# A graph layer on one core: x loaded once for its classes and for the copy of x + be in HBM, and a new order in the set-up

## The diff under test

x is loaded once, by classes. VectorE adds be to a class and writes the sum with features innermost into one of five buffers of 1,024 rows in wide_hot; the head and the rest are made from that buffer, and SyncE stores its rows from there to x_be, 13 stores (the last class in two) instead of five. A sum into a used buffer waits for the rest and the store of the class five before it. The load of a class waits for the sum, no longer for the rest, of the class two before. The rests of a group's classes are made one group later, the tables start at group 3 of turn 0 instead of group 2, and the turned blocks and the masks are made one group later. In the set-up the edge attributes of the first three groups are loaded ahead of dst, and the row sum of group 0 comes ahead of VectorE's work on dst.

```diff
--- before.py
+++ after.py
@@ -80,10 +80,7 @@
 assert PER_TURN == TURN + 1 and DOUBLE == TURN - 1 and TAIL_TILES == NEAR_TILES[0] == TG - 1
 assert FAR_TURN == 2 and len(TABLES) == 5
 CLASSES_AT = [(0, 2), (2, 4), (4, 6), (6, 8), (8, 10), (10, NCLASSES)]
-XB_PARTS = 5
-XB_P = 125
-XB_ROWS = N // (XB_P * XB_PARTS)
-assert XB_P * XB_PARTS * XB_ROWS == N and XB_PARTS == TURN - 1
+XB_BUFFERS = 5
 
 WIN = 64
 GWIN = 448
@@ -144,14 +141,13 @@
         block_table = sb("block_table", [P, 2, len(TABLES), P], BF16)
         identity = sb("identity", [P, P], BF16)
         src_rows = spare[:, 0:P * TG].bitcast(I32).rearrange("p (e t) -> p e t", t=TG)
-        xb_part = [spare[0:XB_P, P * TG + i * XB_ROWS * D:P * TG + (i + 1) * XB_ROWS * D] for i in range(2)]
+        xb = [spare[:, P * TG + i * CX:P * TG + (i + 1) * CX].rearrange("p (b f) -> p b f", f=D)
+              for i in range(XB_BUFFERS)]
         far_mask = sb("far_mask", [P, NFAR_ALL, CB], BF16)
         far_picked = spare[:, 0:D * CB].rearrange("p (f b) -> p f b", b=CB)
 
         far_keys = nc.dram_tensor("far_keys", (NFAR_ALL, P), I32, kind="Internal").ap()
         x_be = nc.dram_tensor("x_be", (N, D), F32, kind="Internal").ap()
-        x_be_parts = x_be.rearrange("(p i r) f -> i p (r f)", p=XB_P, i=XB_PARTS)
-        x_raw_parts = x.rearrange("(p i r) f -> i p (r f)", p=XB_P, i=XB_PARTS)
 
         const = sb("const", [P, 3 + GWIN + NG + NCLASSES])
         unit = const[:, 0:3]
@@ -202,8 +198,7 @@
         far_loaded, src_rows_loaded, keys_stored = sem("far_loaded"), sem("src_rows_loaded"), sem("keys_stored")
         class_loaded = [sem("class_loaded0"), sem("class_loaded1")]
         class_added = sem("class_added")
-        raw_loaded, be_added, x_be_stored = (
-            [sem("raw_loaded0"), sem("raw_loaded1")], sem("be_added"), [sem("x_be_stored0"), sem("x_be_stored1")])
+        x_be_stored = [sem(f"x_be_stored{i}") for i in range(XB_BUFFERS)]
         first_loaded = sem("first_loaded")
         hT_loaded, const_loaded = [sem("hT_loaded0"), sem("hT_loaded1")], sem("const_loaded")
         index_loaded = [sem(f"index_loaded{s}") for s in range(SLOTS)]
@@ -450,27 +445,31 @@
 
             return NFAR + (turn - FAR_TURN) if t == TG - 2 else TURN * (turn - FAR_TURN) + q
 
-        def sp_load_raw(sp, i):
-
-            if i >= 2:
-                sp.wait_ge(x_be_stored[i % 2], 16 * (i // 2))
-            sp.dma_start(xb_part[i % 2], x_raw_parts[i]).then_inc(raw_loaded[i % 2], 16)
-
-        def dve_add_be(dve, i):
-
-            dve.wait_ge(raw_loaded[i % 2], 16 * (i // 2 + 1))
-            part = xb_part[i % 2].rearrange("p (r f) -> p r f", f=D)
-            nc.vector.tensor_tensor(part, part, be_all[0:XB_P].unsqueeze(1).to_broadcast((XB_P, XB_ROWS, D)),
-                                    ALU.add).then_inc(be_added, 1)
-
-        def sp_store_x_be(sp, i):
-
-            sp.wait_ge(be_added, i + 1)
-            sp.dma_start(x_be_parts[i], xb_part[i % 2]).then_inc(x_be_stored[i % 2], 16)
+        def last_rows(b):
+            return min(P, N - FULL * CLASS - b * P)
+
+        def stores_of(k):
+            return LAST_BLOCKS if k == FULL else 1
+
+        def stored_by(k):
+
+            return 16 * sum(stores_of(j) for j in range(k % XB_BUFFERS, k + 1, XB_BUFFERS))
+
+        def sp_store_x_be(sp, k):
+
+            sp.wait_ge(class_added, k + 1)
+            done = x_be_stored[k % XB_BUFFERS]
+            if k < FULL:
+                to = x_be[k * CLASS:(k + 1) * CLASS].rearrange("(b p) f -> p b f", p=P)
+                sp.dma_start(to, xb[k % XB_BUFFERS]).then_inc(done, 16)
+            else:
+                for b in range(LAST_BLOCKS):
+                    first, n = FULL * CLASS + b * P, last_rows(b)
+                    sp.dma_start(x_be[first:first + n], xb[k % XB_BUFFERS][0:n, b, :]).then_inc(done, 16)
 
         def act_load_class(act, k):
             if k >= 2:
-                act.wait_ge(rest_made, k - 1)
+                act.wait_ge(class_added, k - 1)
             act.dma_start(x_class[:, k % 2, :], x_classes[k]).then_inc(class_loaded[k % 2], 16)
 
         def class_blocks(ap, blocks_of):
@@ -480,25 +479,28 @@
 
             if k == FULL:
                 return class_blocks(x_last[:], LAST)[:, :, 0:LAST_BLOCKS]
-            return x_parts[:, 0, k * CX:(k + 1) * CX]
+            return class_blocks(x_parts[:, 0, k * CX:(k + 1) * CX], CB)
 
         def rest_of(k):
 
             if k == FULL:
                 return class_blocks(x_last[:], LAST)[:, :, LAST_BLOCKS:LAST]
-            return x_parts[:, 1, k * CX:(k + 1) * CX]
+            return class_blocks(x_parts[:, 1, k * CX:(k + 1) * CX], CB)
 
         def class_of(k):
 
-            whole = x_class[:, k % 2, :]
-            return class_blocks(whole, CB)[:, :, 0:LAST_BLOCKS] if k == FULL else whole
+            by_feature = xb[k % XB_BUFFERS].rearrange("p b f -> p f b")
+            return by_feature[:, :, 0:LAST_BLOCKS] if k == FULL else by_feature
 
         def dve_class_add(dve, k):
 
             dve.wait_ge(class_loaded[k % 2], 16 * (k // 2 + 1))
-            whole = class_blocks(x_class[:, k % 2, :], CB)
-            nc.vector.tensor_tensor(whole, whole, be_all[:].unsqueeze(2).to_broadcast((P, D, CB)),
-                                    ALU.add).then_inc(class_added, 1)
+            if k >= XB_BUFFERS:
+                dve.wait_ge(rest_made, k - XB_BUFFERS + 1)
+                dve.wait_ge(x_be_stored[k % XB_BUFFERS], stored_by(k - XB_BUFFERS))
+            nc.vector.tensor_tensor(xb[k % XB_BUFFERS].rearrange("p b f -> p f b"),
+                                    class_blocks(x_class[:, k % 2, :], CB),
+                                    be_all[:].unsqueeze(2).to_broadcast((P, D, CB)), ALU.add).then_inc(class_added, 1)
 
         def act_head(act, k):
 
@@ -649,27 +651,22 @@
                 for half in range(2):
                     sp.dma_start(W1_wide[half * D:(half + 1) * D, 0:D], W1).then_inc(diag_loaded, 16)
                 sp.dma_start(const[:], consts).then_inc(const_loaded, 16)
-                sp.dma_start(rel[:], dst).then_inc(dst_loaded, 16)
                 for s in range(SLOTS):
                     sp.dma_start(edge[:, s, :], edges[s]).then_inc(edge_loaded[s], 16)
+                sp.dma_start(rel[:], dst).then_inc(dst_loaded, 16)
 
                 sp_edge(sp, 0, SLOTS)
                 for q in range(SLOTS, TURN):
                     sp_index(sp, 0, q, far=False)
                     sp_edge(sp, *at(0, q, 1))
                 with sp.If(windowed(sp)):
-                    sp_src_rows(sp, 0)
-                    sp_load_raw(sp, 0)
-                    sp_load_raw(sp, 1)
                     for q in range(TURN):
-                        if q < 4:
-                            sp_src_rows(sp, q + 1)
-                        if q == 4:
+                        for k in range(*CLASSES_AT[q]):
+                            sp_store_x_be(sp, k)
+                        if q < len(TABLES):
+                            sp_src_rows(sp, q)
+                        else:
                             sp_store_keys(sp)
-                        if q < XB_PARTS:
-                            sp_store_x_be(sp, q)
-                        if q + 2 < XB_PARTS:
-                            sp_load_raw(sp, q + 2)
                         sp_index(sp, 1, q, far=False)
                         sp_edge(sp, *at(1, q, 1))
                     sp_far(sp, FAR_TURN, 0, TG - 1)
@@ -709,8 +706,8 @@
                     with pool.Fori(1, FAR_TURN) as turn:
                         for q in range(TURN):
                             pool_group(pool, turn, q, far=False)
-                    for i in range(2):
-                        pool.wait_ge(x_be_stored[i], 16 * len(range(i, XB_PARTS, 2)))
+                    for k in range(NCLASSES - XB_BUFFERS, NCLASSES):
+                        pool.wait_ge(x_be_stored[k % XB_BUFFERS], stored_by(k))
                     with pool.Fori(FAR_TURN, TURNS) as turn:
                         for q in range(TURN):
                             pool_group(pool, turn, q, far=True)
@@ -860,7 +857,7 @@
                     for turn in range(FAR_TURN):
                         for q in range(TURN):
                             group(turn, q)
-                            if turn == 1 and q == 1:
+                            if turn == 1 and q == 2:
                                 pe_turn_blocks(pe)
                     with pe.Fori(FAR_TURN, TURNS_PER_CHUNK) as turn:
                         for q in range(TURN):
@@ -933,6 +930,7 @@
                 nc.vector.tensor_scalar(identity[:], numbers[:, 0:P], class_node[:, 0:1], None, ALU.is_equal).then_inc(identity_made, 1)
                 then(nc.vector.tensor_copy(class_nodes, class_node))
 
+                dve_rows(dve, 0, 0, far=False)
                 dve.wait_ge(base_spread, 1)
                 dve.wait_ge(dst_loaded, 16)
                 base = ps_node[:, 0:NG]
@@ -949,7 +947,7 @@
```

(24 more changed lines are left out.)

## The computation

```python
msg = relu(x[src] + edge_attr @ We + be)
aggr = segment_sum(msg, dst, num_segments=N)
h = (1 + eps_gin) * x + aggr
h = relu(h @ W1 + b1) @ W2 + b2
h = where(h >= 0, h, 0.2 * h)
out = layernorm(x + layernorm(h) * gamma + beta)
```

## The kernel as it stood

| | before |
|---|---|
| time, median of 3 | 3544.81 us (3542.68 to 3544.86) |
| profiled execution: its own time / span | 3541.99 us / 3540.1 us |
| PE busy | 3319.8 us (94%) |
| VectorE (DVE) busy | 2180.4 us (62%) |
| GpSimd (POOL) busy | 2634.2 us (74%) |
| ScalarE (ACT) busy | 342.0 us (10%) |
| PE busy, 0 to 160 us in steps of 20 us | 2.84, 6.62, 6.74, 4.49, 3.36, 3.37, 8.42, 5.23 us |
| PE busy, 160 to 180 us | 18.37 us |
| chain that ended last, by engine | PE 48%, DMA 16%, POOL 11%, DVE 11%, issue 11% |

### Profiler output for the unedited kernel

How to read it: one execution, slowest core, us unless ns; L and a number is a source line. 1 busy time by engine, 2 the same in 40 slices (tenths; PEclk the granted TensorE clock), 3 DMA queues, 4 the chain that set the end, 5 groups by cost and what they waited for, 6 DMA issues and landing times.

```text
span 3540.1 us, 61849 instructions
## 1 busy us (share of the span) xinstructions
PE 3319.8 (94%) x19713; PEld 2646.7 (75%) x19713; DVE 2180.4 (62%) x2869; ACT 342.0 (10%) x526; POOL 2634.2 (74%) x2772
## 2 busy tenths in 40 slices
PE   2499999999999999999999999999999999999997
PEld 1277777777777777777777777777777777777775
DVE  5455656656666666666656656556556556666655
ACT  1001101001001001001001001001011011011001
POOL 5677777777777777777777777777777777777775
PEclk6699999999999999999999999999999999999998
DMA  5322222222222222222222222222222222222221
GB/s 165 101 51 52 54 53 51 55 52 51 55 52 53 53 52 55 50 51 57 51 51 57 51 51 54 52 55 51 53 55 53 51 55 53 50 53 54 51 54 41
DMA packets 280328, 199.46 MB, mean 56 GB/s; under 512 B 118394, under 2 KB 232257, under 8 KB 280042
## 3 DMA queue, kind: packets, MB, share of 16 engines
q0 software_dynamic: 88576, 90.88, 12.1%
q1 hardware_dynamic: 184984, 95.03, 10.3%
q10 hardware_dynamic: 6738, 13.16, 1.3%
HBM read 192.16 MB, written 6.64 MB: 56 GB/s over the span
## 4 chain that ended last, share of the span: by engine, by line
PE 48%; DMA 16%; POOL 11%; DVE 11%; issue 11%; DVEq 2%; SPq 1%; ACT 0%; POOLq 0%; ACTq 0%
PE far_x L583 38%; POOL rows L248 11%; DMA rows<-x_be,index 7%; DMA index<-src_groups 6%; PE pre L291 6%; PE win L313 3%; DVE wide_hot L593 3%; DVE far_hot L571 2%; DVE msg L303 2%; PE far_x L585 1%; DVEq L334 1%; DMA x_be<-wide_hot 1%; PE ps_node L355 1%; DMA wide_hot<-x_rows 1%; DVE y L405 0%
## 5 line engine op out<-in xcount | busy, mean ns | idle before, releaser
L248 POOL DMA_INDIRECT rows<-x_be,index x2672 | 2535.5, 949 | 814.4 <-issue 767.8
L583 PE MATMUL far_x<-x_parts,far_hot 128*128 128x512 f32 x10920 | 2615.0, 395 | 25.4 <-DVE wide_hot L593 24.8
L583 PEld LDWEIGHTS far_x<-x_parts,far_hot 128*128 128x128 f32 x10920 | 2020.1, 188 | 467.2 <-issue 41.0
L593 DVE TENSOR_TENSOR wide_hot<-far_x,far_mask 128x512 f32<-128x512 f32 x455 | 313.9, 690 | 909.4 <-PE far_x L585 876.9
L571 DVE TENSOR_TENSOR far_hot<-far_key,dve_const 128x1664 fp32r<-128x1664 int32 x455 | 855.0, 1879 | 0.1
L320 ACT ACTIVATE msg<-msg 128x512 f32<-128x512 f32 x403 | 254.4, 631 | 2692.9 <-DVE msg L303 2690.6
L291 PE MATMUL pre<-We_diag,edge 128*128 128x256 f32 x1612 | 436.1, 394 | 72.3 <-DVE msg L303 59.5
L303 DVE TENSOR_TENSOR msg<-pre,rows 128x512 f32<-128x512 f32 x403 | 276.2, 685 | 293.7 <-DMA rows<-x_be,index 249.6
L291 PEld LDWEIGHTS pre<-We_diag,edge 128*128 128x128 f32 x1612 | 282.1, 193 | 142.6 <-issue 49.0
L313 PEld LDWEIGHTS win<-onehot,msg 128*64 128x64 f32 x6448 | 225.3, 140 | 159.3 <-issue 159.3
L599 DVE TENSOR_REDUCE rows<-wide_hot 128x64 f32<-128x512 f32 x455 | 312.4, 687 | 27.8
(11 more groups left out here) (75 smaller groups left out, 300.8 us busy)
## 6 DMA issues: line engine op xcount, KB each, us to landing
edge<-edge_groups SPq DMA_DIRECT2D x403, 128.0 KB
rows<-x_be,index POOLq DMA_INDIRECT x2672
far_key<-far_keys SPq DMA_DIRECT2D x455, 64.0 KB
index<-src_groups SPq DMA_DIRECT2D x403, 4.0 KB
x_class<-x_classes ACTq DMA_DIRECT2D x13, 256.0 KB, 2.9
hT<-x_T ACTq DMA_DIRECT2D x2, 1568.0 KB, 14.5
xc<-x_chunks ACTq DMA_DIRECT2D x14, 224.0 KB, 2.7
out<-y ACTq DMA_DIRECT2D x14, 224.0 KB, 2.3
```

Of the source, the lines that this page charges most:

```text
L248: pool.indirect_dma_start(out=rows[:, s, t * D:(t + 1) * D], out_offset=None, in_=of, in_offset=bass.IndirectOffsetOnAxis(ap=index[:, s, t ...
L583: nc.tensor.matmul(far_x[:], far_hot[:, buffer, k, :], x_parts[:, part, k * CX:(k + 1) * CX], start=(k == 0 and part == 0), stop=False)
L593: nc.vector.tensor_tensor(far_picked[:], class_blocks(far_x[:], CB), far_mask[:, bass.ds(far_table_row(turn, q, t), 1), :].to_broadcast((P ...
```

## Timing with the edit

New time over old: 0.9913, so faster.

The change takes 31.3 us off: 3512.64 us (median of 4, 3512.0 to 3514.37) against 3543.93 us for the kernel before, run beside it. The ratio is 0.9913, with a 95% interval of 0.9896 to 0.993.

What follows compares the result with a forecast made beforehand. The prediction took GpSimd, issuing gathers one after the other, as the bound, with opening stalls hardly made up later. At most 35 us, about 33 after slower gathers and table waits: 3544.8 - 33 = 3512 us, range 3504 to 3527.

Steps and rivals of the forecast that it cites:

- GpSimd sets the time, and a stall of it in the opening is not made up later: Whole kernel: 2,768 gathers of about 1.25 us take some 3,460 of 3,540 us, so opening stalls are hardly made up.
- Three stalls, 32 us together, go: Opening two turns of groups: GpSimd's stalls of 16.76, 8.26 and 7.13 us, together 32 us, disappear.
- They come from SyncE's order: Opening: a group's index load stands behind a store to x_be of about 9 us and a row load of 7 us.
- The new order of the set-up changes little: Set-up: early first row sum and edge loads change little, since GpSimd is still busy with its first 24 gathers.
- 35 us at most, 33 left: Turn 1: 48 gathers run from about 71 to 131 us, not 165.86; slower gathers and table waits leave about 33.
- Slow small stores as the way to the other side: Opening: stores stay as slow, eight sums wait 9 us each, 72 us in all, giving about 3569 us; slower: chance 0.04.

## Looking back

### Why the prediction was right

The main cause: in the kernel before, x was loaded a second time for its copy in HBM, as raw rows of 640,000 bytes a load through two buffers, and this held the gathers of the opening from two sides. SyncE issued the small index loads behind a store, the wait for it and the raw rows; and VectorE waited for the raw rows ahead of the row sums (the additions of gathered rows, which free their slots for later gathers). The change removed both. Leaving out only the three loads that reuse a buffer, and with them SyncE's waits for the stores, gained 20.4 us of the 31.3. GpSimd still stalled 14.0 us in that kernel, first behind an index load that SyncE issued behind a table's wait and a store of 640,000 bytes; in the changed kernel, with small stores and the index loads of turn 1 issued 11 us or more ahead of their gathers, these stalls are gone too. How that rest divides was not tested.

- *GpSimd sets the time, and a stall of it in the opening is not made up later.* Right. From the first gather out of x_be to the end it was 3374.2 us before and 3374.7 us after, and in that stretch no gather waited more than 0.4 us. In the six experimental kernels, whose openings ended between 134 and 167 us, it was 3373.9 to 3377.0 us: the end moves with the opening one for one, within about 3 us. TensorE is nearly as full (busy 3319.8 us before); whether a faster GpSimd would meet it next was not tested.
- *Three stalls, 32 us together, go.* Right: 16.76 + 8.26 + 7.13 us before, none after behind the 25th gather.
- *They come from SyncE's order: the index load stands behind a store of 9 us and a load of 7 us.* Half of it. In all three cases SyncE sat through a store (8.9, 9.3 and 7.3 us) and then issued the index load, 4 KB, 0.3 us behind 640,000 bytes of raw rows; its gathers began 7.8 to 8.3 us after its issue. Ahead of the first store SyncE had also waited 29.4 us for a table, which the prediction left out. The other half was missed: VectorE waited 20.1 us for the raw rows, ahead of those row sums. With the index loads moved ahead of the table, the store and the raw rows of their group the kernel took 3536.53 us, only 8 us less, since gathers then waited 9.00, 9.59 and 6.88 us for those row sums. With only the tables moved behind the stores it took 3532.6 us, 10.5 us less. Neither reordering alone won the 31 us; both together were not run. The change leaves neither wait: the class sums exist on VectorE anyway, and nothing is loaded for the store.
- *The new order of the set-up changes little.* Right: alone it gave 3544.87 us (ratio 1.0004), and with it undone the changed kernel took 3511.81 us. The reason given, that GpSimd is still busy with its first 24 gathers, held less well: it waited 5.46 us for the 25th instead of 2.64, which started at 38.79 us instead of 35.96.
- *35 us at most, 33 left.* The opening gave 30.3 us. The 48 gathers of turn 1 were to run from about 71 to 131 us; they ran from 73.93 to 135.53. They began some 3 us late, as the 25th gather did, and nothing in the sum stood for that. They took 61.6 us instead of 60, since some gathers lasted up to 1.50 us instead of 0.94; that was allowed for. The time came out at 3512.64 us, beside a forecast of 3512, partly by luck: the gain was 31.3 us and not 33, and the kernel before took 3543.93 us beside the changed one, not 3544.8.
- *Slow small stores as the way to the other side.* Didn't happen: a store of a class, 256 KB in rows of 256 bytes, landed in 4.4 us (median of twelve), less than the 8.88 us of a large one, and VectorE has no wait for a store among its rows after.

The Trainium skill (DMA: Bandwidth & Descriptors, section "Queues, rings and completion order") says that on each DMA engine the descriptors of one issuer's queue are consumed in ring order. The trace agrees: with raw rows 0.3 us ahead of it on SyncE's queue an index load held its gathers for 8.3 us, and the last of the steps in which it landed came right behind those of the raw rows (see the last section), while in the changed kernel one with no other issue of SyncE in the 4 us ahead of it, at 136.81 us, landed in 1.65 us.

The bytes by themselves were not the cause. With a second load of x added to the changed kernel that nothing reads, it took 3516.9 us, about 4 us more than without it and still 27.7 us less than the kernel before. There no index load left right behind such a load; the nearest was 4.9 us behind.

### What to carry to other kernels

When one engine issues work back to back for nearly the whole span, read its start-up stalls first: each microsecond there was worth a microsecond at the end. Ask of a stall what would end it next if its first cause were gone; here a late index load hid a late row sum, and the fix had to remove what delayed both. A load is dear where a wait for it, or the load itself, stands right ahead of small work that others need; the same bytes cost about 4 us where neither was so.

### What the hardware showed that was not expected

Reading or writing with features far apart made elementwise work slower. The groups of the kernel after by shape, 40 to 140 us (busy us, mean ns):

```profile
L501 DVE TENSOR_TENSOR wide_hot<-x_class,be_all 128x512 f32<-128x512 f32 x13 | 12.5, 1035 | 1.8 <-DMA x_class<-x_classes 1.8
L508 ACT ACTIVATE x_parts<-wide_hot 128x512 fp32r<-128x512 f32 x12 | 12.3, 1073 | 38.9 <-DVE wide_hot L501 38.9
L513 DVE TENSOR_TENSOR x_parts<-wide_hot,x_parts 128x512 fp32r<-128x512 f32 x12 | 11.7, 1019 | 0.0
```

The same three were 685, 629 and 691 ns before, with contiguous elements. Now one operand steps 256 bytes from element to element, in runs of eight, and they take 1.5 to 1.7 times as long. The Trainium skill (Advanced Engine Details and Errata, section "Memory Cachelines") says that SBUF has lines of 16 bytes and that an access to another line each time pays a penalty; the trace agrees, with these numbers, though no run varied the step alone. No stall followed from it here: VectorE's busy time between 40 and 140 us rose from 40.6 to 57.6 us, about 8.5 us of it in these sums and rests, and no gather of the opening behind the 25th started more than 0.31 us after the end of the one before it.

A load of 125 partitions landed in five late steps, a store of 128 in sixteen. The trace records a landing as steps of the transfer's semaphore. For the raw rows issued at 79.13 us it has one step at 79.56 us, just behind the issue, and five at 86.12 to 86.35; for a 256 KB store of the changed kernel, issued at 56.09 us, sixteen at 59.55 to 60.07. Of the sixteen steps of the index load issued at 79.44 us, eleven came at 81.68 to 81.96 and five at 86.30 to 86.53, right behind the raw rows' five. It looks as if the raw rows ran on five of the core's 16 DMA engines and the index load waited there; the trace doesn't name the engine of a packet, and no run loaded the same rows in another shape, so how much of the stalls lay in this is open.
